# Expert weights of a routed projection: spread over the partitions by DMA loads instead of by a matmul with a selector

## What was changed

The matmul with the selector is gone, and with it the selector, the split of the weights (a ScalarE copy and a VectorE subtraction for each block) and the clearing of four tiles. The turned weights of a block (16 x 512, now plain float32) are stored to DRAM, and for each expert one DMA load with a source that repeats the row on 128 partitions (256 KB) fills one of four SBUF tiles `w_all`. Bank 3 now holds x0T: ScalarE copies it there once a block, after VectorE has read the bank for the last expert of the block before. VectorE multiplies bank 3 by `w_all`. The turning and copying of the weights stand one slot sooner, and so do the stages of the attention over heads. The stores of zeros go one every fourth slot, and the gathers of pathway rows stand at other slots of the block.

```diff
-XS, KEYS, TURNED, MIRROR, TOP, EXP, VALS, TOTAL, O_TURNED, OUTS, SQUARE, LOGITS = (
-    -39, -36, -35, -28, -27, -26, -24, -20, -16, -15, -14, -13)
-UNIT, BEST, MASK, GATE_EXP, WEIGH, W_HI, SPLIT, WT = -12, -11, -10, -9, -8, -7, -6, -5
-PROD = (-34, -32, -31, -30)
-SUM = (-33, -31, -30, -29)
+    -40, -37, -36, -29, -28, -27, -25, -21, -16, -15, -14, -13)
+UNIT, BEST, MASK, GATE_EXP, WEIGH, W_TOK, WT, X0 = -12, -11, -10, -9, -8, -7, -6, -4
+PROD = (-35, -33, -32, -31)
+SUM = (-34, -32, -31, -30)
-GATHER, CLEAR, CLEARS = 3, 8, 15
+GATHER, CLEARS = (2, 3, 5, 6), 15
...
-    sel = at(R, 0, "sel", [P, E0, P], F32R)
+    w_all = several(W_RING, R, 0, "w_all", [P, BLK])          # W_RING = 4
+    w_rows = nc.dram_tensor("w_rows", (NBLK * E0, BLK), F32, kind="Internal").ap()
...
         def weights_turned(b):
-            w.wait_ge(*route_dve.at(b, "lo"))
+            w.wait_ge(*route_act.at(b, "tok"))
             for j in range(TILES):
-                i = turn(bank[7][0:LO + E0, col(j)], whl[b % 2][:, j, :])
+                i = turn(bank[7][0:E0, col(j)], w_tok[b % 3][:, j, :])
             i.then_inc(*route_pe.up(b, "turned"))
-        def spread(n):
-            b, k = divmod(n, E0)
-            w.wait_ge(*setup_dve.at(0, "sel"))
-            w.wait_ge(*route_act.at(b, "wT"))
-            if n >= 1:
-                w.wait_ge(*z_made.at(n - 1, "z"))
-            e.matmul(bank[3], sel[:, k, :], wT[b % 2], start=True, stop=True).then_inc(
-                *spread_made.up(n, "z"))
...
-            w.wait_ge(loaded["sel"], 16)
-            e.tensor_copy(sel, sel_raw.unsqueeze(2).broadcast_to([P, E0, P])).then_inc(*setup_dve.up(0, "sel"))
-        def weights_lo(b):
-            w.wait_ge(*route_act.at(b, "hi"))
-            wp = whl[b % 2]
-            e.tensor_tensor(wp[:, :, LO:LO + E0], w_bank, wp[:, :, 0:E0], ALU.subtract).then_inc(
-                *route_dve.up(b, "lo"))
         def scale_input(n):
             b = n // E0
-            w.wait_ge(*spread_made.at(n, "z"))
-            w.wait_ge(*outs_act.at(b, "x3"))
+            w.wait_ge(w_spread[n % W_RING], 16 * (n // W_RING + 1))
+            w.wait_ge(*x0_act.at(b, "copied"))
             if n >= 3:
                 w.wait_ge(*z_split.at(n - 3, "z"))
             else:
                 await_weights(w)
-            e.tensor_tensor(z[n % 3], x0T[b % 3], bank[3], ALU.mult).then_inc(*z_made.up(n, "z"))
+            e.tensor_tensor(z[n % 3], bank[3], w_all[n % W_RING], ALU.mult).then_inc(*z_made.up(n, "z"))
...
-            e.activation(whl[b % 2][:, :, 0:E0].bitcast(F32R), w_bank, ACT.Copy).then_inc(
-                *route_act.up(b, "hi"))
+        def x0_copied(b):
+            w.wait_ge(*outs_act.at(b, "x3"))
+            if b > 0:
+                w.wait_ge(*z_made.at(E0 * b - 1, "z"))
+            e.activation(bank[3], x0T[b % 3], ACT.Copy).then_inc(*x0_act.up(b, "copied"))
...
+        def store_weights(b):
+            w.wait_ge(*route_act.at(b, "wT"))
+            e.dma_start(w_rows[E0 * b:E0 * (b + 1), :], wT[b % 2]).then_inc(w_stored[b % 2], 16)
+        def spread_weight(n):
+            b = n // E0
+            w.wait_ge(w_stored[b % 2], 16 * (b // 2 + 1))
+            if n >= W_RING:
+                w.wait_ge(*z_made.at(n - W_RING, "z"))
+            e.dma_start(w_all[n % W_RING], w_rows[n:n + 1, :].broadcast_to([P, BLK])).then_inc(w_spread[n % W_RING], 16)
...
-        for g in range(END):
-            if g < TABLES and g % 16 == 0 and g // 16 + 4 < NBLK:
+        for g in range(WT, END):
+            due(g, WT, store_weights)
+            if 0 <= g - WT < NZ0:
+                spread_weight(g - WT)
+            if 0 <= g < TABLES and g % 16 == 0 and g // 16 + 4 < NBLK:
                 load_x(g // 16 + 4)
-            if g % 16 >= CLEAR and 8 * (g // 16) + g % 16 - CLEAR < 2 * CLEARS:
-                clear(8 * (g // 16) + g % 16 - CLEAR)
+            if g >= 0 and g % 4 == 1 and g // 4 < 2 * CLEARS:
+                clear(g // 4)
```

More of the change, by code:

```diff
@@ L36 @@
 LO = 32
+W_RING = 4
 RSQRT_SEED = 0x5F3759DF
@@ L187, in build @@
     ident, ones, iota = const[:, 0:128], const[:, 128:256], const[:, 256:272]
-    sel_raw = whole("sel_raw", [P, E0])
     x1 = whole("x1", [P, NBATCH, P])
@@ L196, in build @@
     terms = [whole(f"terms{k}", [P, P, E0 // 2 + 1]) for k in range(2)]
-    wT = [whole(f"wT{k}", [P, BLK], F32R) for k in range(2)]
+    wT = [whole(f"wT{k}", [P, BLK])[0:E0, :] for k in range(2)]
     style = whole("style", [P, 2, NBATCH])
@@ L222, in build @@
     second_way, put, less, grown = several(4, J, 0, "gate", [P, TILES, E0])
-    whl = several(2, J, 0, "whl", [P, TILES, LO + E0])
     sn = at(J, 0, "sn", [P, E0])
@@ L349, in build @@
     sorted_rows = [nc.dram_tensor(f"sorted{k}", (SORTED_ROWS, ROW), F32, kind="Internal").ap() for k in range(2)]
+    w_rows = nc.dram_tensor("w_rows", (NBLK * E0, BLK), F32, kind="Internal").ap()
     pw_rows = nc.dram_tensor("pw_rows", (NBATCH, P, 2 * P), F32, kind="Internal").ap()
     planes = nc.dram_tensor("planes", (PAD_ROWS + 2 * NTOK, P), F32, kind="Internal").ap()
-    loaded = {n: semaphore("ld_" + n) for n in ("const", "p64", "p0", "sel", "x1", "p1", "tabs", "idval", "tok",
+    loaded = {n: semaphore("ld_" + n) for n in ("const", "p64", "p0", "x1", "p1", "tabs", "idval", "tok",
                                                 "pm64", "pm32", "p2")}
@@ L357, in build @@
     w_loaded = [semaphore(f"w_loaded{k}") for k in range(len(stage))]
+    w_stored = [semaphore(f"w_stored{k}") for k in range(2)]
+    w_spread = [semaphore(f"w_spread{k}") for k in range(W_RING)]
     ff_loaded = [semaphore(f"ff_loaded{k}") for k in range(E1)]
@@ L361, in build @@
     pw_stored = [semaphore(f"pw_stored{k}") for k in range(2)]
-    pw_loaded = [semaphore(f"pw_loaded{k}") for k in range(NBLK)]
+    pw_loaded = semaphore("pw_loaded")
     rows_zeroed = [semaphore(f"rows_zeroed{k}") for k in range(2)]
@@ L371, in build @@
     setup_dve = signal("setup_dve", *numbered("style", "squares", "added", "seed", ("n", 9), "sn",
-                                              "sig", "awmax", "awless", "awinv", "aw", "sel"))
+                                              "sig", "awmax", "awless", "awinv", "aw"))
     setup_act = signal("setup_act", "tanh", "awexp")
-    zeroed = signal("zeroed", "whl0", "whl1", "wT0", "wT1", "row")
+    zeroed = signal("zeroed", "row")
     weight_hi = signal("weight_hi", "w")
@@ L388, in build @@
     outs_act = signal("outs_act", *numbered(("s", 4), ("x", 4)))
-    route_act = signal("route_act", "square", "exp", "tok", "hi", "wT")
+    route_act = signal("route_act", "square", "exp", "tok", "wT")
     route_pe = signal("route_pe", "logits", "turned")
@@ L393, in build @@
         "log", ("top", 4), "top", ("idx", 4), "gate", "none", "less", "pick0", "pick1", "first", "second", "both", "put",
-        "mask", "weigh", "sum", "inv", "w", "lo"))
-    spread_made = signal("spread_made", "z")
+        "mask", "weigh", "sum", "inv", "w"))
+    x0_act = signal("x0_act", "copied")
     z_made = signal("z_made", "z")
@@ L916, in _ @@
                 project_lo(g)
-            if 0 <= g + 4 < NZ0:
-                spread(g + 4)
             if g == MLP:
@@ L1329, in pathway @@
             w.wait_ge(*norm_act.at(b, "n1z3"))
-            w.wait_ge(pw_loaded[b], 16)
+            w.wait_ge(pw_loaded, 16 * (b + 1))
             if b > 0:
@@ L1528, in _ @@
             step(route, 3)
-            due(g, SPLIT, weights_lo)
             due(g, TOP, top_score)
@@ L1672, in route_exp, with weights_out @@
             e.activation(grown, less, ACT.Exp).then_inc(*route_act.up(b, "exp"))
-        def weights_hi(b):
-            w.wait_ge(*zeroed.at(0, "whl1"))
+        def weights_out(b):
             w.wait_ge(*route_dve.at(b, "w"))
@@ L1678, in weights_hi @@
                 w.wait_ge(*attn_dve.at(b - 3, "w_out"))
+                w.wait_ge(*route_pe.at(b - 3, "turned"))
             e.activation(w_tok[b % 3], w_bank, ACT.Copy).then_inc(*route_act.up(b, "tok"))
-            if b > 1:
-                w.wait_ge(*route_pe.at(b - 2, "turned"))
-            e.activation(whl[b % 2][:, :, 0:E0].bitcast(F32R), w_bank, ACT.Copy).then_inc(
-                *route_act.up(b, "hi"))
         def weights_copied(b):
@@ L1687, in weights_copied @@
             if b > 1:
[L1688 to L1691, removed]
+                w.wait_ge(w_stored[b % 2], 16 * (b // 2))
+            e.activation(wT[b % 2], bank[7][0:E0, :], ACT.Copy).then_inc(*route_act.up(b, "wT"))
+        def x0_copied(b):
[3 more added lines that the diff above has]
+            e.activation(bank[3], x0T[b % 3], ACT.Copy).then_inc(*x0_act.up(b, "copied"))
         def round_z(n):
@@ L1876, in _ @@
             due(g, GATE_EXP, route_exp)
-            due(g, W_HI, weights_hi)
+            due(g, W_TOK, weights_out)
             due(g, WT, weights_copied)
@@ L1887, in _ @@
                 weight(c)
+            due(g, X0, x0_copied)
             due(g, MIRROR, mirror)
```

(21 more changed lines are left out.)

## The computation

```python
def _L0_ffn_ref(hidden_states, sim_matrix, gates, q_proj, k_proj, v_proj, o_proj):
    x = hidden_states.reshape(n, c)                   # n = 4096 tokens, c = 128
    logits = normalised(x) @ normalised(sim_matrix) - sigmoid(gates)
    ...
    w = softmax(masked, axis=-1)                      # n x 16
    def moe_proj(p):                                  # p: 16 x 128 x 128
        y = jnp.einsum('nc,ech->neh', x, p)
        return jnp.einsum('ne,neh->nh', w, y)
    q, k, v = moe_proj(q_proj), moe_proj(k_proj), moe_proj(v_proj)
    ... attention of b x t = 32 x 128, one head ...
    z = jnp.einsum('ne,nh->enh', w, o)
    out = jnp.einsum('enh,ehc->nc', z, o_proj)
```

## Baseline

| | before |
|---|---|
| median of 3 runs | 845.99 us (843.45 to 846.56) |
| the profiled execution, its own time | 845.02 us |
| its span in the trace | 843.2 us |
| mean granted clock of TensorE | 0.975 |
| TensorE matmuls busy | 695.5 us (82%) |
| VectorE busy | 630.0 us (75%) |
| ScalarE busy | 542.5 us (64%) |
| GpSimd busy | 514.7 us (61%) |
| DMA | 67.74 MB, mean 80 GB/s |

### Its profile

How to read it: one execution, slowest core, us unless ns; L and a number is a source line. 1 busy time by engine, 2 the same in 40 slices (tenths; PEclk the granted TensorE clock), 3 DMA queues, 4 the chain that set the end, 5 groups by cost and what they waited for, 6 DMA issues and landing times.

```text
span 843.2 us, 12740 instructions
## 1 busy us (share of the span) xinstructions
PE 695.5 (82%) x3283; PEld 518.6 (62%) x3283; DVE 630.0 (75%) x1816; ACT 542.5 (64%) x1555; POOL 514.7 (61%) x473
## 2 busy tenths in 40 slices
PE   2113698999999999999889999998787889799991
PEld 1002475787777778777768768675455557566660
DVE  3797987889898998898888967877688965522432
ACT  5422444567786777777657768667778766566771
POOL 4944789697695795985955324454213465776561
PEclk9999999999999999999999999999979999999996
DMA  7500069195592761001003101015013222226425
GB/s 225 196 0 12 1 126 160 53 169 81 103 158 50 123 75 38 14 5 51 1 0 106 33 13 63 32 45 212 29 36 85 80 71 57 77 79 189 121 77 165
DMA packets 81767, 67.74 MB, mean 80 GB/s; under 512 B 6817, under 2 KB 74561, under 8 KB 81569
## 3 DMA queue, kind: packets, MB, share of 16 engines
q1 hardware_dynamic: 75616, 53.36, 30.3%
q0 software_dynamic: 6080, 13.58, 4.8%
HBM read 33.28 MB, written 33.63 MB: 79 GB/s over the span
## 4 chain that ended last, share of the span: by engine, by line
PE 42%; DVE 23%; POOL 12%; ACT 10%; issue 10%; DMA 2%; SPq 1%; POOLq 0%; DVEq 0%; ACTq 0%
PE bank L631 6%; POOL av_l L1938 6%; PE bank L632 6%; PE bank L638 5%; PE bank L549 3%; ACT terms L1747 3%; POOL planes L1997 3%; PE bank L872 3%; DVE z_l L1172 2%; PE bank L620 2%; POOL zl_l L1944 2%; PE bank L690 2%; PE bank L692 2%; PE bank L691 2%; DVE osum_l L1053 2%
## 5 line engine op out<-in xcount | busy, mean ns | idle before, releaser
L1944 POOL TENSOR_TENSOR zl_l<-z_l,zh_l 128x512 fp32r<-128x512 f32 x128 | 166.2, 1301 | 119.2 <-ACT zh_l L1697 118.7
L1747 ACT ACTIVATE terms<-bank,w_out_l 128x128 f32<-128x128 f32 x512 | 164.4, 500 | 75.1 <-PE bank L692 69.7
L1938 POOL TENSOR_TENSOR av_l<-sc_l,kd_l 128x512 f32<-128x512 f32 x124 | 150.6, 1247 | 34.3 <-ACT sc_l L1640 29.3
L631 PE MATMUL bank<-zh_l,wqkvhi_l 128*128 128x512 f32 x384 | 154.3, 402 | 2.3 <-ACT qT_l L1706 2.3
L632 PE MATMUL bank<-zh_l,wqkvlo_l 128*128 128x512 f32 x384 | 152.0, 396 | 0.0
L1997 POOL DMA_INDIRECT planes<-res_l,dest_l x78 | 76.5, 981 | 65.5 <-ACT res_l L1864 31.9
L638 PE MATMUL bank<-zl_l,wqkvhi_l 128*128 128x512 f32 x384 | 112.4, 401 | 1.4 <-POOL zl_l L1944 1.4
L1172 DVE TENSOR_TENSOR z_l<-x0T_l,bank 128x512 f32<-128x512 f32 x128 | 87.1, 681 | 30.6 <-PE bank L620 28.4
L1697 ACT ACTIVATE zh_l<-z_l 128x512 fp32r<-128x512 f32 x128 | 85.3, 667 | 25.4 <-PE bank L638 20.2
L1053 DVE TENSOR_REDUCE osum_l<-av_l 128x32 f32<-128x512 f32 x128 | 82.7, 678 | 11.9 <-POOL av_l L1938 11.6
L631 PEld LDWEIGHTS bank<-zh_l,wqkvhi_l 128*128 128x128 f32 x384 | 72.6, 189 | 21.1 <-issue 5.2
(11 more groups left out here) (289 smaller groups left out, 1530.6 us busy)
## 6 DMA issues: line engine op xcount, KB each, us to landing
sorted<-zero_row SPq DMA_DIRECT2D x30, 585.0 KB, 15.2
xs_l<-sorted SPq DMA_DIRECT2D x78, 65.0 KB, 1.9
pw_rows<-pw_row_l SPq DMA_DIRECT2D x32, 128.0 KB, 1.7
pw_l<-pw_rows SPq DMA_DIRECT2D x8, 512.0 KB, 3.8
parts_l<-planes SPq DMA_DIRECT2D x16, 256.0 KB, 5.3
w_ff_l<-in_w_ff SPq DMA_DIRECT2D x8, 384.0 KB, 6.5
xT_l<-in_xT SPq DMA_DIRECT2D x8, 256.0 KB, 7.8
x<-in_x_tok SPq DMA_DIRECT2D x1, 2048.0 KB, 10.2
```

Source lines behind the costliest of these rows:

```text
L631: e.matmul(bank[i], wqkv[0][:, k, i, :], zh[n % RING], start=k == 0, stop=False)
L1747: e.activation(terms[four // 2][:, :, n % 8], ob[:, col(i)], ACT.Copy, bias=0.0, scale=w_out[b % 2][:, j, n:n + 1]).then_inc(*out_act.up(b ...
L1938: e.tensor_tensor(dst, p, v, ALU.mult).then_inc(*av_made.up(av_count(b, n)[0], "av"))
L1944: e.tensor_tensor(zl[n % RING], z[n % 3], zh[n % RING].bitcast(F32), ALU.subtract).then_inc(*z_split.up(n, "z"))
```

## A guess before measuring

The prediction took TensorE to bound the kernel through the 128 slots, with VectorE close behind. It summed 846 - 17 (matmul removed) + 2 (DMA round trip) = 831 us, 8 times in 10 between 817 and 846.

## Timing with the edit

The edit saved 3.3% of the run time.

The changed kernel takes 818.55 us (median of 9 runs, 814.99 to 821.66) beside 845.78 us of the kernel before in the same sessions: a ratio of 0.9673, 95% interval 0.9651 to 0.9695, some 27 us less. The profiled execution spans 817.2 us.

A forecast was written before the change was run, and what follows sets the result against it.

The forecast's parts named there:

- TensorE bounds the slots: Through the 128 slots TensorE sets the pace: busy 96.07 of 100 us between 250 and 350 us, VectorE 88.78.
- One matmul of 512 columns costs 0.23 us, not the 0.40 us of its record: In quiet stretches, thirteen matmuls per 3.01 us slot: each costs TensorE about 0.23 us, though recorded as 0.40 us.
- 30 us at most, from the matmul's time alone: Removing one of thirteen matmuls in each of 128 slots saves 128 x 0.23 = 30 us at most.
- the waits of the loop: Between TensorE and VectorE, per window: the spread waits 3.3 us for VectorE's product, the product 4.6 us for the spread.
- A bit more than half of it, 17 us, since VectorE would be 95% busy: In the slots, VectorE's load and its waits on scores, terms and heads leave 17 of the 30 us as gain.
- the discount of 13 us: In the slots, the reduction from 30 us at most to 17 us expected, for VectorE's waits on scores, terms and heads.
- 2 us more ahead of slot 0 for the DMA round trip: Before slot 0, block 0's store and first load add 1.7 + 2.8 us, partly hidden by the earlier slot: 2 us.
- A load must land within about three slots, and will: Each 256 KB load has 10 us; 2.8 us plus perhaps 4 us behind a zero store every fourth slot fits.
- The feared case: Loads queue behind zero stores or SyncE's waits; VectorE waits some 3 us, 30 times or more: 855 us; slower 0.10.

## Looking back

### Why the prediction was right in its direction and short in its size

**The main cause.** The change made the kernel 27 us faster, 845.78 to 818.55 us, through two things of one matmul: the time it took on TensorE, and the loop of waits that it closed between TensorE and VectorE. With only the matmul put back into the changed kernel (waiting for nothing new) it took 833.2 us, 14.6 us more. With only the two waits of the loop put back (TensorE at the end of slot n for VectorE's product n + 3, VectorE's product n for the last matmul of slot n - 4), and no work, it took 838.0 us, 19.5 us more. With both it took 847.6 us, the time of the kernel before (ratio 1.0003, interval 0.9981 to 1.0025). With the waits put back one slot looser it took 819.6 us, as if they weren't there.

**"TensorE bounds the slots": right for the middle of the run.** It was busy for 96.07 of 100 us before, between 250 and 350 us, and for 99.40 after. Between 380 and 560 us it was busy for 166.88 of 180 us before and 163.30 after, and there the change won little.

**"One matmul of 512 columns costs 0.23 us, not the 0.40 us of its record": right.** The slot distance in the chain (3.01 us for thirteen matmuls) gave 0.23. Put back alone, the matmul made each of blocks 2 to 4, of 16 slots, 3.5 us longer, 0.22 us a slot. The Trainium skill, "TensorE: Matmul & The Clock Gate", section "Back-to-back issue gap", gives about 216 ns for an isolated 512-column matmul at the upper clock, and "~131 ns/MM" as the sustained spacing of weight load and matmul pairs. This trace agrees roughly with the first and not with the second; for these float32r pairs the measured 0.22 to 0.23 us decides.

**"30 us at most, from the matmul's time alone": incomplete.** The gain of 27 us stayed under the bound, but that is luck, for the bound lacked a term. It took the matmul's time as all that could be won and named the waits of the loop (3.3 and 4.6 us in a window of 100) without adding any of them. In the middle blocks (2 to 4), where TensorE was nearly always busy, the gain was 5.3 us a block, against 3.7 us by the matmul. The missing 1.6 us is what the 3.3 us said: two idle times of 1.65 us in the window, one a block. Over the whole run the two parts do not add up so neatly. Given back alone the matmul cost 14.6 us and the two waits 19.5 us; together they cost 28 to 29 us. With the matmul gone TensorE reaches the wait sooner and waits longer: in the same window it idled there for 4.0 us with the loop put back alone, 1.7 us with both put back.

**"A bit more than half of it, 17 us, since VectorE would be 95% busy": wrong, and this is the term that made the forecast short.** The 17 us came out at 27. VectorE did come to 95.92 us in 100, just as worked out, and it gave back next to nothing: the middle blocks won more than the matmul's whole time. A busy share near full on a second engine isn't a loss by itself if its results have slack. The waits that the discount of 13 us named shrank with the change: between 198 and 340 us VectorE waited 4.9 us for the scores before and 1.6 us after, and 3.0 us for the terms before and 0.9 us after. ScalarE's wait for the output matmuls fell from 11.7 to 2.7 us between 250 and 350 us.

**What the loop did.** The spread of expert n + 3 stood at the end of slot n - 1, in one PSUM bank, so VectorE couldn't start product n + 3 before slot n began, and TensorE couldn't leave slot n before the product was done. By the starts of the instructions between 198 and 340 us, product n + 3 never started sooner than 0.20 us after slot n's first matmul; the median was 0.45 us, and a tenth came later than 1.94 us. A slot took 3.0 us in quiet stretches and 3.4 us in the median. VectorE's instructions ran in the order of its program, and between the products stand some of 1.35 us each. So once a block a product came too late and TensorE waited, and where VectorE was free early it couldn't work ahead. After the change the median start is 2.66 us and a tenth comes later than 3.59 us; in 24 of 43 slots the product ended after the next slot had begun, where the old loop would have held TensorE. Now TensorE stands idle for 0.6 us in 100. One slot of slack was enough (819.6 us). The Trainium skill, "Perfetto Trace Analysis", section "Optimization Strategy", says that the same gap repeated on the engine that should be saturated can mean too few buffers for the next tile. This case agrees: TensorE's gap of 1.65 us ahead of the spread came back at the same place of each of blocks 2 to 4, it was that of a single bank, and four SBUF tiles took its place.

**Why the last blocks gave little.** Blocks 1 to 4 gave 20.2 us of the gain, and blocks 5 to 7 only 5.7 us; put back alone, the matmul cost 3.6 us in those last three blocks, not 10.8 us. Two things that the prediction did not name stand in the traces. The first is the second layer, whose stages start there: in block 5 of the changed kernel TensorE stood idle for 7.5 us of 65.2 until steps of the second layer's MLP were done, beside 2.4 us for them in the kernel before. The second is TensorE's clock. In the kernel before, the profile has the granted clock at 1.00 (2.4 GHz) from 98 to 579 us. In the changed kernel it was at the lower level (1.2 GHz) from 400.3 to 407.2 us, after TensorE had stood idle from 389.0 to 391.6 us and, when it fell, was idle again from 398.3 to 402.1 us; and from 530.1 to 533.5 us, after an idle time from 526.7 to 529.3 us. Block 6, which kept the upper level, gave 3.4 us, as much as the matmul's time; blocks 5 and 7, with the lower level in them, gave 0.9 and 1.4 us. At half the clock these 10 us hold up to 5 us less work of TensorE, an estimate from the two stretches. With the matmul put back alone the granted clock between 380 and 560 us was 0.99, beside 0.96 without it, so a part of what that matmul costs came back there. No run kept the clock up, so how the loss divides between the second layer's waits and the clock is not shown.

**"2 us more ahead of slot 0 for the DMA round trip": not found.** Block 1 started at 143.9 us before and 143.4 us after. The first projection matmul came even sooner (90.0 us against 94.3), and the following slots took that back.

**"A load must land within about three slots, and will": right.** 256 KB landed in 3.0 to 7.7 us, median 3.6. With the loads cut to one partition each, and thus 33 MB gone, the kernel took 817.6 us: no measurable difference. The feared case, products that wait behind the zero stores, did not occur; with four tiles to fill, a slow landing has slots to hide in. Its price of 855 us did not follow from its own terms either: a wait of 3 us, 30 times, is 90 us, and 855 us is only 24 us above the 831 us forecast. Whether it would have occurred with the zero stores at their old pace was not tried. The new order by itself, without the rest, was worth 1.3 us (843.9 us, ratio 0.9979, interval 0.9962 to 0.9995).

### What to carry to other kernels

A small operation that two busy engines hand back and forth costs more than its duration: count how many slots of slack the hand-over leaves, and price a slack of less than one slot as a term of its own. The idle time ahead of the operation on the engine that sets the pace, taken per block, is a first estimate (1.65 us here), and the whole can be measured at once by adding or loosening the two waits without any work. Slack is worth something without the removed instruction: with the matmul put back and the loop left cut, the kernel was still 12 us faster than before. Loads are a cheap way to get a deeper ring where the DMA engines have time (here a share of 0.41 before, 0.64 after). An engine that is 95% busy isn't a reason to halve a gain, as long as its results are not due within the same slot. When TensorE gets less to do, look at its granted clock in the profile after: here it fell in places where it had not fallen before.

### What the runs showed of the hardware that was not expected

A load that repeats one 2 KB row of DRAM on 128 partitions (256 KB) landed in 3.6 us in the median while zero stores of 585 KB went through the same queue, and 128 of them, 33 MB more read from HBM (33.28 to 66.82 MB), left every engine's busy time between 250 and 350 us within 0.9 us of the run without them. The zero stores landed in a median of 15.2 us when one was issued each slot, in 6.6 us with one in four slots, and in 7.4 us at that pace with the loads between them.

The changed kernel, with less work for TensorE, had the lower granted clock: 0.964 to 0.973 over its 11 executions, median 0.968, beside 0.967 to 0.983, median 0.976, over 26 executions of the kernel before.
